# Next tile's layer norm and routing in ten pieces, high parts written by ScalarE

## What was changed

The five steps for the next tile become ten, one after each of the experts 1 to 10. The high parts of the tokens and of the hidden values are written by ScalarE; VectorE only subtracts, for the tokens straight from PSUM. XT and RT on TensorE now wait for those subtractions, which read the same PSUM tiles. Ahead of XT the squares for the norm stay on ScalarE, in the same place of its list.

```diff
+        AHEAD = ("LN1", "LNV", "LN2", "LN3", "XT", "XS", "RT", "RTS", "RTK", "RTC")
...
                 if nxt:
-                    s += {2: [("LN1", 1 - u)], 3: [("LN2", 1 - u)], 4: [("XT", 1 - u)], 5: [("XS", 1 - u)], 6: [("RT", 1 - u)]}.get(e, [])
+                    s += {n + 1: [(k, 1 - u)] for n, k in enumerate(AHEAD)}.get(e, [])
...
-        LINKS = {"LN1": 2, "XS": 1, "RT": 9}
+        LINKS = {"LN1": 1, "LNV": 1, "RT": 2, "RTS": 2, "RTK": 2, "RTC": 3}
...
-                    if k == "LN1":
+                    if k == "LNV":
 
                         pool.wait_ge(s_var, wk.count(k, 1))
                         nc.gpsimd.tensor_tensor(rstd[:, :], var[:, :], power[:, :], ALU.pow).then_inc(s_rstd, 1)
...
                     if k == "XT":
 
-                        pe.wait_ge(s_ln, wk.count(k, 1))
+                        pe.wait_ge(s_ln, wk.count(k, 1, 2))
+
                         wait(pe, s_cos, wk.count(k, 1))
+                        wait(pe, s_xparts, wk.count(k))
...
                     elif k == "RT":
                         u = s[1]
 
-                        pe.wait_ge(s_xtc, wk.count(k, 1, DC))
+                        pe.wait_ge(s_xparts, wk.count(k, 1))
...
                         for c in range(DC):
                             act.wait_ge(s_xt, wk.count(k, 0, DC) + (c + 1))
+                            nc.scalar.activation(xnT_hi[u][:, c, :].bitcast(F32R), xps[c][:, :], ACT.Copy).then_inc(s_xhi, 1)
                             nc.scalar.activation(xnT[u][:, c, :], xps[c][:, :], ACT.Copy).then_inc(s_xtc, 1)
...
                         nc.scalar.activation(sg[j][:, :], gps[j][:, :], ACT.Silu).then_inc(s_sg, 1)
+                        act.wait_ge(s_hwhole, wk.count(k, 1))
+                        nc.scalar.activation(hT[j][:, :].bitcast(F32R), h_whole[j][:, :], ACT.Copy).then_inc(s_hhigh, 1)
...
                         link(wk, ins, 1)
+                    elif k == "LNV":
                         for b in range(Q):
                             ins = nc.vector.bn_aggr(mv[:, b, :], stats[:, b, :])
-                        link(wk, ins, 2)
+                        link(wk, ins, 1)
                         nc.vector.tensor_scalar_add(var[:, :], mv[:, :, 1], EPS).then_inc(s_var, 1)
-                    elif k == "LN2":
+                    elif k in ("LN2", "LN3"):
                         u = s[1]
 
                         dve.wait_ge(s_rstd, wk.count(k, 1))
-                        for b in range(Q):
+                        for b in range(2) if k == "LN2" else range(2, Q):
...
                     elif k == "XS":
                         u = s[1]
 
-                        hold(s_xtc, wk.count("XT", 0, DC))
-                        link(wk, nc.vector.tensor_copy(xnT_hi[u][:, :, :].bitcast(F32R), xnT[u][:, :, :]), 1)
-                        nc.vector.tensor_tensor(xnT_lo[u][:, :, :].bitcast(F32R), xnT[u][:, :, :], xnT_hi[u][:, :, :], ALU.subtract).then_inc(s_xparts, 1)
+                        for c in range(DC):
+                            dve.wait_ge(s_xhi, wk.count(k, 0, DC) + (c + 1))
+
+                            dve.wait_ge(s_xtc, wk.count(k, 0, DC) + (c + 1))
+                            ins = nc.vector.tensor_tensor(xnT_lo[u][:, c, :].bitcast(F32R), xps[c][:, :], xnT_hi[u][:, c, :], ALU.subtract)
+                        ins.then_inc(s_xparts, 1)
...
                                                 ninv[:, :].unsqueeze(2).to_broadcast([P, Q, E]), ALU.mult).then_inc(s_cos, 1)
+                    elif k == "RTS":
                         dve.wait_ge(s_th, wk.count(k, 1))
-                        link(wk, nc.vector.tensor_scalar(score[:, :, :], th[:, :, :], 0.5, 0.5, ALU.mult, ALU.add), 3)
+                        link(wk, nc.vector.tensor_scalar(score[:, :, :], th[:, :, :], 0.5, 0.5, ALU.mult, ALU.add), 1)
                         for b in range(Q):
                             ins = nc.vector.max(best[:, b, :], score[:, b, :])
-                        link(wk, ins, 4)
-
+                        link(wk, ins, 2)
+                    elif k == "RTK":
                         for b in range(Q):
                             ins = nc.vector.match_replace(rest[:, b, :], best[:, b, :], score[:, b, :], -1.0)
-                        link(wk, ins, 5)
-                        link(wk, nc.vector.tensor_reduce(ksum[:, :], best[:, :, :], AX.X, ALU.add), 6)
-                        link(wk, nc.vector.reciprocal(kinv[:, :], ksum[:, :]), 7)
...
+                        link(wk, ins, 1)
+                        link(wk, nc.vector.tensor_reduce(ksum[:, :], best[:, :, :], AX.X, ALU.add), 2)
+                    elif k == "RTC":
+                        u = s[1]
+                        link(wk, nc.vector.reciprocal(kinv[:, :], ksum[:, :]), 1)
...
-                        nc.vector.tensor_tensor(h_whole[j][:, :], ups[j][:, :], sg[j][:, :], ALU.mult).then_inc(s_hchain, 1)
-                        hold(s_hchain, wk.count(k, 0, 2) + 1)
-                        nc.vector.tensor_copy(hT[j][:, :].bitcast(F32R), h_whole[j][:, :]).then_inc(s_hchain, 1)
-                        dve.wait_ge(s_hchain, wk.count(k, 1, 2))
+                        nc.vector.tensor_tensor(h_whole[j][:, :], ups[j][:, :], sg[j][:, :], ALU.mult).then_inc(s_hwhole, 1)
+                        dve.wait_ge(s_hhigh, wk.count(k, 1))
                         nc.vector.tensor_tensor(hT_lo[j][:, :].bitcast(F32R), h_whole[j][:, :], hT[j][:, :], ALU.subtract).then_inc(s_h, 1)
```

More of the change, by code:

```diff
@@ L1806, in moe_phase @@
         s_chain, s_fence = sem("vector_chain"), sem("fence")
-        s_xparts, s_hchain = sem("x_split"), sem("hidden_chain")
+        s_xhi, s_xparts = sem("x_highs_made"), sem("x_split")
+        s_hwhole, s_hhigh = sem("hidden_whole_made"), sem("hidden_highs_made")
+        AHEAD = ("LN1", "LNV", "LN2", "LN3", "XT", "XS", "RT", "RTS", "RTK", "RTC")
         def tile(u, prev, nxt):
@@ L1817, in tile @@
                 if nxt:
-                    s += {2: [("LN1", 1 - u)], 3: [("LN2", 1 - u)], 4: [("XT", 1 - u)], 5: [("XS", 1 - u)], 6: [("RT", 1 - u)]}.get(e, [])
+                    s += {n + 1: [(k, 1 - u)] for n, k in enumerate(AHEAD)}.get(e, [])
             return s
-        pre = [("LN1", 0), ("LN2", 0), ("XT", 0), ("XS", 0), ("RT", 0)]
+        pre = [(k, 0) for k in AHEAD]
         body = tile(1, True, True) + tile(0, True, True)
@@ L1845, in emit @@
                         u = s[1]
-                        wait(sp, s_acc, wk.count("DN", -(X + 1)))
+                        wait(sp, s_acc, wk.count("DN", -X))
                         sp.dma_start(xs[u][:, :, :], token_rows(x_in, wk.count("LN1", 0, Q), Q)).then_inc(s_x[u], 16)
@@ L1950, in emit @@
                         u = s[1]
-                        act.wait_ge(s_ln, wk.count(k, 1))
+                        act.wait_ge(s_ln, wk.count(k, 1, 2))
                         wait(act, s_norm, wk.count(k))
@@ L2028, in emit @@
                                                 ninv[:, :].unsqueeze(2).to_broadcast([P, Q, E]), ALU.mult).then_inc(s_cos, 1)
+                    elif k == "RTS":
                         dve.wait_ge(s_th, wk.count(k, 1))
-                        link(wk, nc.vector.tensor_scalar(score[:, :, :], th[:, :, :], 0.5, 0.5, ALU.mult, ALU.add), 3)
+                        link(wk, nc.vector.tensor_scalar(score[:, :, :], th[:, :, :], 0.5, 0.5, ALU.mult, ALU.add), 1)
                         for b in range(Q):
                             ins = nc.vector.max(best[:, b, :], score[:, b, :])
-                        link(wk, ins, 4)
+                        link(wk, ins, 2)
+                    elif k == "RTK":
                         for b in range(Q):
                             ins = nc.vector.match_replace(rest[:, b, :], best[:, b, :], score[:, b, :], -1.0)
-                        link(wk, ins, 5)
-                        link(wk, nc.vector.tensor_reduce(ksum[:, :], best[:, :, :], AX.X, ALU.add), 6)
-                        link(wk, nc.vector.reciprocal(kinv[:, :], ksum[:, :]), 7)
-                        link(wk, nc.vector.scalar_tensor_tensor(kept[:, :, :], rest[:, :, :], 0.0, score[:, :, :], ALU.is_lt, ALU.mult), 8)
-                        link(wk, nc.vector.tensor_tensor(comb[u][:, :, :], kept[:, :, :], kinv[:, :].unsqueeze(2).to_broadcast([P, Q, E]), ALU.mult), 9)
+                        link(wk, ins, 1)
[3 more added lines that the diff above has]
+                        link(wk, nc.vector.reciprocal(kinv[:, :], ksum[:, :]), 1)
+                        link(wk, nc.vector.scalar_tensor_tensor(kept[:, :, :], rest[:, :, :], 0.0, score[:, :, :], ALU.is_lt, ALU.mult), 2)
+                        link(wk, nc.vector.tensor_tensor(comb[u][:, :, :], kept[:, :, :], kinv[:, :].unsqueeze(2).to_broadcast([P, Q, E]), ALU.mult), 3)
                     elif k == "GU":
```

## The computation

```python
def _L1_ffn_ref(x, gate_w, w_gate, w_up, w_down, sw_gate, sw_up, sw_down):
    E, H, K = (16, 128, 8)
    xf = x.reshape(-1, d)
    logits = _l2norm(xf) @ _l2norm(gate_w).T
    scores = jax.nn.sigmoid(logits)
    topk_scores, topk_idx = jax.lax.top_k(scores, K)
    topk_w = topk_scores / jnp.sum(topk_scores, axis=-1, keepdims=True)
    combine = jnp.sum(jax.nn.one_hot(topk_idx, E, dtype=xf.dtype) * topk_w[..., None], axis=1)
    g = jnp.einsum('nd,edh->neh', xf, w_gate)
    u = jnp.einsum('nd,edh->neh', xf, w_up)
    y = jnp.einsum('neh,ehd->ned', jax.nn.silu(g) * u, w_down)
    routed = jnp.einsum('ned,ne->nd', y, combine)
    shared = jax.nn.silu(xf @ sw_gate) * (xf @ sw_up) @ sw_down
    return (routed + shared).reshape(b, l, d)
...
x = x + _L1_ffn_ref(_layernorm(x, axis=-1), ...)
```

## Baseline

| | |
|---|---|
| time, median of 3 | 5743.24 us (5737.63 to 5749.27) |
| span of the profiled execution | 5733.7 us |
| busy over the span | PE 4849.5 us (85%), DVE 3638.6 (63%), ACT 2277.7 (40%), POOL 818.3 (14%) |
| this block's 16 tiles | about 4450 to 5733 us |
| in the 80 us from 4500 on | PE 75.51 busy, DVE 66.01, ACT 13.60 |
| Silu, 128x512, ACT | 597 ns each, x272 |
| xnT copied out of PSUM, 128x512, ACT | 576 ns each, x32 |
| hT cast, 128x512, DVE | 427 ns each, x272 |
| batch-norm statistics, 128x256, DVE | 410 ns each, 4 per tile |
| xnT_hi cast and xnT_lo, 128x1024, DVE | 681 and 1225 ns, one of each per tile |

### Its profile

One profiled execution on the slowest core, in us unless ns is written; L12 is line 12 of the kernel. 1 busy time (PEld: TensorE's weight loads), 2 busy tenths in 40 slices (PEclk: granted clock), 3 DMA queues, 4 the chain that ended last, 5 costly groups with the idle time before them and its releaser, 6 DMA issues. The chain is left out here.

```text
span 5733.7 us, 112795 instructions
## 1 busy us (share of the span) xinstructions
PE 4849.5 (85%) x35621; PEld 4281.9 (75%) x35621; DVE 3638.6 (63%) x13088; ACT 2277.7 (40%) x8231; POOL 818.3 (14%) x971
## 2 busy tenths in 40 slices
PE   5999999999799997507997777688885999999998
PEld 5988889888688886405886544577774888887887
DVE  4555555554577775387675566566664887787777
ACT  2555554555577775100221111577774111111111
POOL 1000000000111111102553222111113000000000
PEclk9999999999899998556998777899997999999999
DMA  2000000000111111201332110111112000000000
GB/s 65 20 20 18 16 20 18 20 17 13 53 49 48 48 48 59 88 0 48 90 83 39 36 37 33 48 52 52 51 49 74 12 16 16 12 12 16 16 12 8
DMA packets 149032, 205.51 MB, mean 36 GB/s; under 512 B 18144, under 2 KB 122864, under 8 KB 148720
## 3 DMA queue, kind: packets, MB, share of 16 engines
q1 hardware_dynamic: 110416, 110.41, 6.3%
q0 software_dynamic: 38400, 92.31, 5.7%
HBM read 143.95 MB, written 58.72 MB: 35 GB/s over the span
## 5 line engine op out<-in xcount | busy, mean ns | idle before, releaser
L599 ACT ACTIVATE xattn_prob<-xattn_prob,xattn_nmax 128x128 f32<-128x128 f32 x2048 | 792.6, 392 | 79.7 <-DVE xattn_nmax L655 79.4
L655 DVE CUSTOM_DVE_ANT_0 xattn_prob<-xattn_s,xattn_maskadd 128x128 f32<-128x128 f32 x2048 | 452.3, 286 | 135.7 <-PE xattn_s L489 135.7
L1967 ACT ACTIVATE moe_sg<-moe_g 128x512 f32<-128x512 f32 x272 | 162.4, 597 | 921.7 <-PE moe_g L1924 921.0
L599 ACT ACTIVATE attn_prob<-attn_prob,attn_nmax 128x128 f32<-128x128 f32 x1024 | 396.6, 391 | 128.3 <-DVE attn_nmax L655 128.3
L2064 DVE SCALAR_TENSOR_TENSOR moe_acc<-moe_d,moe_comb,moe_acc 128x256 f32<-128x256 f32 x960 | 396.7, 475 | 9.2 <-PE moe_d L1935 9.2
L599 ACT ACTIVATION_READ_ACCUMULATOR xattn_prob<-xattn_prob,xattn_nmax 128x1 f32 x2048 | 391.8, 191 | 0.0
L1935 PE MATMUL moe_d<-wdown_high,moe_hT 128*128 128x256 f32 x1088 | 311.8, 287 | 66.3 <-DVE moe_acc L2064 66.3
L605 ACT ACTIVATE xattn_probT<-xattn_t 128x512 f32<-128x512 f32 x512 | 300.6, 587 | 155.2 <-PE xattn_t L497 152.7
L497 PE MATMUL xattn_t<-ident,xattn_prob 128*128 128x128 f32 x2048 | 326.4, 288 | 2.8 <-ACT xattn_probT L605 1.7
L542 PE MATMUL attn_m<-attn_xnT_high,wqkv_high 128*128 128x256 f32 x1024 | 308.0, 301 | 12.4 <-DVE attn_oT_low L687 10.4
L489 PE MATMUL xattn_s<-xattn_kT,xattn_qT 64*128 64x128 f32 x4096 | 310.4, 293 | 1.7 <-DVE xattn_kT L702 0.9
(11 more groups left out here) (333 smaller groups left out, 13837.4 us busy)
## 6 DMA issues: line engine op xcount, KB each, us to landing
xattn_cs<-ctx SPq DMA_DIRECT2D x64, 256.0 KB, 2.8
x_after_xattn<-xattn_xout POOLq DMA_DIRECT2D x128, 128.0 KB, 2.0
expert_w_full<-L_ffn_W SPq DMA_DIRECT2D x16, 1024.0 KB, 6.3
attn_xs<-x SPq DMA_DIRECT2D x32, 256.0 KB, 2.7
attn_xres<-x POOLq DMA_DIRECT2D x64, 128.0 KB, 2.3
x_after_attn<-attn_xout POOLq DMA_DIRECT2D x64, 128.0 KB, 2.0
xattn_xs<-x_after_attn SPq DMA_DIRECT2D x32, 256.0 KB, 3.4
xattn_xres<-x_after_attn POOLq DMA_DIRECT2D x64, 128.0 KB, 3.1
```

What stands on the lines that cost most here:

```text
L599: nc.scalar.activation(prob[g % 2][:, h, :], prob[g % 2][:, h, :], ACT.Exp, scale=-1.0, bias=nmax[g % 2][:, h:h + 1], accum_out=rsum[g][:, ...
L655: nc.vector.tensor_tensor_reduce(out=prob[g % 2][:, h, :], in0=s_ps[g % 2][j][:, P * kk:P * kk + P], in1=add, scale=-scale, scalar=BIG, op ...
L1967: nc.scalar.activation(sg[j][:, :], gps[j][:, :], ACT.Silu).then_inc(s_sg, 1)
```

## Expected

TensorE was taken to bound the block. Per tile, 2.0 us less stall and some 1.3 us less clock loss make 3.3 us, over 15 tiles 49 us: predicted 5694 us, range 5668 to 5728.

## On the chip

Faster: a run takes 0.69% less time than it did.

The changed kernel takes 5702.15 us (median of 4 runs, 5696.47 to 5703.21) against 5740.43 us for the kernel before (median of 4) on the same chip: a ratio of 0.9931, 95% interval 0.9918 to 0.9943, some 38 us. The profiled execution spans 5700.0 us, against 5733.7 before.

What follows compares the result with a forecast made beforehand.

Steps and rivals of the forecast that it cites:

- TensorE bounds the block: Experts without next-tile work: 4.13 us from one h to the next, VectorE idle 0.57 us of it; expected still 4.13.
- The clock loss mostly goes: Without TensorE stalls of up to 3.2 us, most of the clock loss goes, on average some 1.3 us per tile.
- Stalls fall by 2.0 us per tile: Next-tile work spread over ten experts: stall per tile, 5.6 us before, becomes 2.0 us less.
- ScalarE's copy of the hidden values: After h, a ScalarE copy of about 0.58 us replaces a cast of 0.43 and a held wait of 0.15.
- ScalarE's list ahead of the next Silu: ScalarE waits for h before its copy, so its XT step, about 3.75 us, and the tanh precede the next Silu.
- the strongest way to the other side: Late Silu and pieces all exceeding the slack: 2 us more per tile, 5773 us; slower was given 0.06.
- VectorE's pieces of 1.3 to 0.7 us: Ten next-tile pieces against roughly 0.5 us slack each: excess 1.2 us in first four, 0.7 at XS, 1.8 in last three.
- the three terms: Excess of VectorE's pieces over the slack per tile: first four 1.2 us, XS 0.7, last three 1.8.

## Review

### Why the prediction was right, and where its sum was off

The forecast was 5694 us (5668 to 5728) and the measured 5702 us. Way, mechanism and range held; the gain is 38 us where 49 were forecast. That the time came this close is in part luck, since two errors in the stalls left after the change nearly cancel (below).

The main cause: the layer norm and routing of the next tile no longer come as single long pieces on VectorE. Doing only that, with all casts left on VectorE, made the kernel 52 us faster than before (5688.9 against 5741.3). Moving only the casts to ScalarE, with five pieces, gave 5742.0 us, no gain. Down products waited for VectorE up to 3.2 us before and up to 1.1 after. The gain has two halves: less stall, and a TensorE clock that no longer falls to 1.2 GHz behind the long waits.

Point by point (a step is the time from the start of h at one expert to the next):

- *TensorE bounds the block, an expert takes 4.13 us, VectorE has about half a microsecond of slack.* Right: VectorE alone needs 3.48 us when it sets the pace (3.57 in the changed kernel). Work beyond the difference at one expert delays TensorE. A plain expert still takes 4.13 us after the change, as forecast (4.14 to 4.18 in the mean over the steps from 13 to 15).
- *The clock loss mostly goes, 1.3 us per tile.* Right in kind and nearly in size: time at 1.2 GHz fell from 41.0 to 10.2 us. Counted as half lost, that is 1.03 us per tile, nearly half of the 2.15 us per tile that the two traces differ by. All eight falls behind VectorE's routing step are gone; the three that are left begin where the loop over two tiles turns, with TensorE idle for 1.9 to 2.6 us, which the change doesn't touch. With three routing pieces joined again on the changed kernel ten falls behind VectorE's work came back, 51.2 us in all, and the kernel took 5730.0 us. This was the only edit, so the length of a piece on VectorE is what brings the slow clock back. The matmuls of 512 columns start 0.43 us apart at 1.2 GHz and 0.23 at 2.4, so a little less than half of the slow time is lost. The Trainium skill, "TensorE: Matmul & The Clock Gate", section "HAM oscillation — how this bites in real kernels", counts the penalty of throttled time as half of it. The trace nearly agrees (47%).
- *Stalls fall by 2.0 us per tile, from 5.6 to 3.6.* This is the term that was mis-sized: they fell by 1.1, from 4.9 to 3.8. That is what a tile takes beyond 17 plain experts, without clock loss, without the 1.3 us of the loop turn, and without the transposes and router matmuls. These last take 2.5 us and not 2: in the kernel before, the eight transposes hold the next gate matmul from 4944.74 to 4945.54, and the 16 router matmuls from 4953.97 to 4955.67. So most of the miss is in the level before, which was 0.7 lower than assumed.
- *The step that failed: ScalarE's copy of the hidden values replaces a cast and a held wait at no cost.* It cost 1.24 us per tile, with the late Silu of the next point. With that cast back on VectorE the kernel took 5680.2 us and its stalls were 2.6 us per tile, against 3.8. The copy was put at 0.58 us, from a copy out of PSUM; from SBUF it takes 632 ns, and h to hT_lo grew from 1.31 to 1.39 us, paid at every expert where VectorE sets the pace. The Trainium skill, "VectorE: DVE Perf Modes", section "The TRN2 errata — SBUF-src ops pay a fixed extra latency per instruction", gives ScalarE 224 + N cycles from SBUF and 172 + N from PSUM at 1.2 GHz, by which an estimate is 613 and 570 ns. The trace has 632 ns from SBUF and 576 to 597 from PSUM: the order agrees, and both are longer.
- *ScalarE's list ahead of the next Silu* was named as the strongest way to the other side and left out of the sum. It is real and small, 0.5 us per tile. ScalarE of the changed kernel at expert 5 (timeline; the copies and the Silu behind them):

```profile
4935.76 0.63 ACT L1976 ACTIVATE moe_hT<-moe_h 128x512 fp32r<-128x512 f32 x1 [1.71 <-DVE moe_h L2063]
4936.30 0.40 ACT L1961 ACTIVATE moe_square<-moe_xn 128x256 f32<-128x256 f32 x1
...
4937.90 0.57 ACT L1965 ACTIVATE moe_xnT_hi<-moe_x 128x512 fp32r<-128x512 f32 x1
...
4939.33 0.59 ACT L1966 ACTIVATE moe_xnT<-moe_x 128x512 f32<-128x512 f32 x1
4939.81 0.60 ACT L1974 ACTIVATE moe_sg<-moe_g 128x512 f32<-128x512 f32 x1
```

The squares can't start before the hidden copy, which waits for h, and the Silu of expert 6 starts with no idle time ahead of it: ScalarE is late. The next h waits 1.84 us for it, and the step from expert 5 is 5.47 us against 4.96 with the hidden cast on VectorE.

- *VectorE's pieces of 1.3 to 0.7 us exceed the slack by 1.2, 0.7 and 1.8 us.* The first four and the last three came out at 1.45 and 1.86 us (their steps less 4.13 each). The steps with XT, XS and RT are 3.16 us over, and less the 2.5 us of TensorE's own work that is 0.7, of which the Silu is 0.5. So the sum holds, but not for its reasons. The forecast's own list gives 1.5 us for the last three (0.9, 1.2 and 1.1, each less 0.57), and 1.8 only with RT's 0.9 as a fourth. With the hidden cast back on VectorE the three terms are 1.1, 0.2 and 1.6 us: the pieces alone stall less than was forecast, and the copy that was put at nothing fills the difference.

### What to carry to other kernels

Where two engines run in lock step and the second has little slack, what side work costs is set by how much of it stands at one place, not by its share of busy time: cut it so that each piece is near the slack, and count the slack once for each place. Taking an instruction off the slower engine gives nothing when that engine must then wait for the result at once; compare the length of the chain (cast 0.43 us and its wait, against a copy of 0.63 us), and look at what the new instruction holds up in the other engine's order. A stall of TensorE of some 3 us can be paid twice, once as waiting and once at the lower clock: with the three routing pieces joined, 0.9 us more stall per tile brought 1.4 us of clock with it. So long waits are worth more than their sum. And place every fall of the clock by what stands ahead of it, for not all have the cause that is being worked on.

### What the runs showed of the hardware

The clock falls follow the long waits, but not one for one. A wait of TensorE of 2.8 to 3.2 us for VectorE comes once per tile in the kernel before, and eight falls follow in 15 tiles. With the routing joined again the waits are 2.3 to 2.8 us and ten falls follow; with only the high parts moved and five pieces they are 2.3 to 2.8 us too, with seven falls. In the three kernels with ten short pieces no fall follows VectorE's work, where the listed waits are at most 1.1 us. The idle time of 1.9 to 2.6 us at the loop turn is followed by a fall at some turns and not at others (three of five in the changed kernel). Why a given tile is spared stays open. Kernels with long pieces also varied more from run to run (14 to 16 us from lowest to highest in 10 to 19 runs, against 5 to 7 us in 4 runs of each kernel with ten pieces), which the number of runs may in part explain.

The waits listed for TensorE are too short where they are many. From 4600 to 5620 us, down products are listed as waiting 55.4 us for VectorE before and 27.7 after. Read from starts (how much later than the usual 0.23 us the first matmul of a down product follows the one ahead), it is 60.4 and 40.4 us. The modelled end of a matmul overlaps the next one's start by some 0.17 us (rows of 0.28 us that start 0.115 apart). Each of the 63 waits listed after the change is short by that, which makes 10.7 us, and a gap shorter than that is not listed at all. The stalls taken from the steps, 4.9 us per tile before and 3.8 after, also lie above the listed 4.3 and 2.1. So stalls that are spread are better read from starts, such as the 4.13 us from h to h.
